# Attention with batches of four units, three score banks, and maxima through four single banks

**Profiler page.** The page is one execution under the profiler, slowest core; times in us unless marked ns, Lnnn a source line. Parts: engine busy times, 40 slices in busy tenths (PEclk is TensorE's granted clock), DMA queues, the critical chain, the costliest instruction groups (busy, mean ns, idle before and its releaser), DMA issues. The chain is left out here.

```text
span 5060.3 us, 91002 instructions
## 1 busy us (share of the span) xinstructions
PE 4845.9 (96%) x32156; PEld 3613.2 (71%) x32157; DVE 2860.4 (57%) x4683; ACT 2267.5 (45%) x4431; POOL 2346.6 (46%) x1775
## 2 busy tenths in 40 slices
PE   6999996899999999999998789999899999999999
PEld 4788885555555555555555578888799987689999
DVE  6222227778777777877773532222555548665444
ACT  4222224366666666666664322222444335444433
POOL 1545514178788788888874035443411106520000
PEclk8999997799999999999999989999999999999999
DMA  7223228433333333333334733232433322151110
GB/s 220 82 90 102 92 69 305 140 75 74 74 75 75 72 75 74 74 74 77 72 70 109 228 96 104 91 96 82 159 102 101 101 72 80 59 191 59 51 51 30
DMA packets 254012, 496.49 MB, mean 98 GB/s; under 512 B 31728, under 2 KB 86000, under 8 KB 253424
## 3 DMA queue, kind: packets, MB, share of 16 engines
q0 software_dynamic: 62656, 220.24, 18.8%
q1 hardware_dynamic: 191024, 271.73, 16.2%
HBM read 262.74 MB, written 121.63 MB: 76 GB/s over the span
## 5 line engine op out<-in xcount | busy, mean ns | idle before, releaser
L1442 DVE TENSOR_REDUCE attend_mx<-attend_am_ps 128x1 f32<-128x1024 f32 x1024 | 1215.5, 1209 | 361.6 <-PE attend_am_ps L1322 361.6
L1429 POOL TENSOR_TENSOR attend_pairs<-attend_pt 128x1024 f32<-128x1024 f32 x512 | 1261.7, 2465 | 307.2 <-ACT attend_pt L1413 306.7
L1413 ACT ACTIVATE attend_pt<-attend_sc_ps 128x512 f32<-128x512 f32 x2048 | 1113.3, 595 | 647.6 <-PE attend_sc_ps L1311 602.6
L1311 PE MATMUL attend_sc_ps<-attend_qst,attention_kst 98*128 98x512 f32 x2048 | 800.9, 432 | 7.1 <-ACT attend_pt L1413 7.1
L1322 PE MATMUL attend_am_ps<-attention_kst,attend_qst 96*128 96x512 f32 x2048 | 666.1, 408 | 12.3 <-DMA attend_qst<-q_parts 8.9
L1311 PEld LDWEIGHTS attend_sc_ps<-attend_qst,attention_kst 98*128 98x128 f32 x2048 | 345.0, 188 | 374.7 <-ACT attend_pt L1413 264.3
L1340 PE MATMUL attend_pv_ps<-attend_pt,attention_v 128*32 128x256 f32 x8192 | 549.2, 385 | 0.4 <-ACT attend_pt L1413 0.4
L718 DVE TENSOR_TENSOR expert_ac<-expert_gu_ps,expert_gl 128x512 f32<-128x512 f32 x144 | 99.7, 692 | 666.1 <-ACT expert_gl L682 666.1
L1322 PEld LDWEIGHTS attend_am_ps<-attention_kst,attend_qst 96*128 96x128 f32 x2048 | 391.6, 193 | 115.7 <-DVE attend_mx L1442 44.8
L1803 ACT ACTIVATE ffn_sg<-ffn_gu_ps,ffn_gs 128x256 f32<-128x256 f32 x352 | 167.1, 475 | 506.9 <-PE ffn_gu_ps L1724 503.4
L682 ACT ACTIVATE expert_gl<-expert_gu_ps 128x512 f32<-128x512 f32 x144 | 86.3, 599 | 676.5 <-PE expert_gu_ps L619 644.5
(11 more groups left out here) (346 smaller groups left out, 9256.4 us busy)
## 6 DMA issues: line engine op xcount, KB each, us to landing
attend_pairs<-attend_pairs POOLq DMA_DIRECT2D x192, 512.0 KB
weights_raw<-experts_dram POOLq DMA_DIRECT2D x76, 512.0 KB
ys<-expert_ob SPq DMA_DIRECT2D x144, 256.0 KB
attend_qst<-q_parts SPq DMA_DIRECT2D x192, 128.0 KB
yn<-route_yb SPq DMA_DIRECT2D x64, 256.0 KB
ffn_xb<-x SPq DMA_DIRECT2D x64, 256.0 KB
ffn_rb<-x SPq DMA_DIRECT2D x64, 256.0 KB
keyvalue_xb<-x SPq DMA_DIRECT2D x64, 256.0 KB, 2.8
```

The source lines that it names most:

```text
L1311: pe.matmul(sc[:, g, :], kst[0:KROWS + 2, b * S + kt * P:b * S + (kt + 1) * P], qst[0:KROWS + 2, k, hh:hh + 4, :], start=True, stop=True). ...
L1413: act.activation(pt[:, u % RING, g * 4 * P:(g + 1) * 4 * P], sc[:, g, :], ACT.Exp, scale=HD ** -0.5).then_inc(p_rdy, 1)
L1429: pool.tensor_tensor(pairs[:, j, :], pt[:, 2 * p % RING, :], pt[:, (2 * p + 1) % RING, :], ALU.add).then_inc(pair_rdy, 1)
L1442: dve.tensor_reduce(mx[:, u // 2, u % 2:u % 2 + 1], am[:, u % 2, :], AX.X, ALU.max).then_inc(mx_rdy, 1)
```

**Starting point.**

| | before |
|---|---|
| time, median of 3 | 5061.03 us (5059.96 to 5065.57) |
| the profiled execution | 5061.89 us, span 5060.3 us |
| attention's maximum matmuls, first and last start | 954.4 and 2673.2 us |
| PE busy in 1200 to 1400 us | 200.00 us of 200, granted clock 1.00 |
| DVE, ACT, POOL busy in that stretch | 158.93, 128.69, 161.70 us |

**Task.**

```python
q = (x @ q_w.T).reshape(b, s, HEADS, HEAD_DIM).transpose(0, 2, 1, 3)
k = x @ k_w.T
v = x @ v_w.T
scores = jnp.einsum('bhqd,bkd->bhqk', q, k) * SCALE
attn = jax.nn.softmax(scores.astype(jnp.float32), axis=-1).astype(q.dtype)
out = jnp.einsum('bhqk,bkd->bhqd', attn, v)
```

**Patch.** Batches hold four units instead of two. The scores go through three banks in turn instead of two; the maxima go through four banks of 512 columns in turn, with one DVE reduction for each bank, instead of two double banks with one reduction each for 1024 columns. Values and sums share one bank; it was one for each of the two halves. ACT copies values and sums to SBUF (`kept`), and DVE's reciprocals and products read them there. The turned maxima pass through one of the maxima's banks. Maxima run 24 units ahead instead of 32. In a batch, the sums now stand ahead of the values.

```diff
-BATCH = 2
+BATCH = 4
+SBANKS, MBANKS = 3, 4
+LEAD = 24
 RING = 8
-PAIRS = UNITS // BATCH
+PAIRS = UNITS // 2
...
-OUT_AT = 4
+KBLOCKS = S // (4 * P)
 PIECES = 4
-TURN_AT = 10
...
-        mx = mem.sb("mx", [P, HEADS, 2])
+        mx = mem.sb("mx", [P, HEADS, KBLOCKS])
...
-        sc = mem.ps("sc", [P, 2, 4 * P])
-        am = mem.ps("am", [P, 2, 8 * P])
-        pv = mem.ps("pv", [P, 2, 2, 2 * P])
+        kept = mem.sb("kept", [P, 2, 2, 2 * P])
+        sc = mem.ps("sc", [P, SBANKS, 4 * P])
+        am = mem.ps("am", [P, MBANKS, 4 * P])
+        pv = mem.ps("pv", [P, 2, 2 * P])
...
+        HALVES = 2 * N
+        BATCHES = N * UNITS // BATCH
+        PIECES_ALL = 2 * N * UNITS
+        HPIECES = 2 * QT
+        PER_HALF = QT // BATCH
+        SUMS = len(QUADS) + HPAIRS - 1 - QUADS[-1]
+        AHEAD = 2 * BATCH + SBANKS
+        def turn_due(c, i):
+            half, at = divmod(c + 2, PER_HALF)
+            return half if at == 0 and i == 3 and 0 <= half < HALVES else None
+        am_use = []
+        for c in range(-LEAD // BATCH, BATCHES):
+            for i in range(2 * BATCH):
+                if 2 * (c * BATCH + LEAD) + i < PIECES_ALL:
+                    am_use.append(("max", 2 * (c * BATCH + LEAD) + i))
+                if turn_due(c, i) is not None:
+                    am_use.append(("turn", turn_due(c, i)))
+        am_slot = {use: k for k, use in enumerate(am_use)}
...
+            for p in range(c * BATCH // 2, (c + 1) * BATCH // 2):
+                for lag in (LAG_QUAD, LAG_SUM):
+                    half, j = divmod(p - lag, HPAIRS)
+                    if 0 <= half < HALVES and (j in QUADS if lag == LAG_QUAD else j > QUADS[-1]):
+                        due.append((half, j))
             return due
...
-            maxima(0, 0, 0)
-            def step(n, k, i, b, nb):
-                more = not (isinstance(n, int) and n + 2 >= N)
-                maxima(n, k, 1)
-                sp.wait_ge(s_rdy, n * (2 * UNITS) + 2 * QT)
-                if more:
-                    load(n + 2, k, 0)
-                if nb is not None:
-                    maxima(n + 1, 1 - k, 0)
-                sp.wait_ge(s_rdy, n * (2 * UNITS) + 2 * UNITS)
-                if more:
-                    load(n + 2, k, 1)
-            rounds(sp, step)
+            maxima(0)
+            for x in range(HALVES):
+                if x + 1 < HALVES:
+                    maxima(x + 1)
+                if x + 4 < HALVES:
+                    sp.wait_ge(s_rdy, HPIECES * (x + 1))
+                    load(x + 4)
...
+            def am_bank(use):
+                k = am_slot[use]
+                if k >= MBANKS:
+                    kind, which = am_use[k - MBANKS]
+                    pe.wait_ge(mx_rdy if kind == "max" else mT_kept, which + 1)
+                return k % MBANKS
+            def score(s):
+                half, r = divmod(s, HPIECES)
+                n, h = divmod(half, 2)
+                kt, g = divmod(r, 2)
+                if r == 0:
                     pe.wait_ge(m_in[h], n * 32 + 32)
-                pe.wait_ge(p_rdy, n * (2 * UNITS) + (2 * u + g + 1))
+                pe.wait_ge(p_rdy, s + 1)
                 hh = h * HALF + g * 4
-                pe.matmul(sc[:, g, :], kst[0:KROWS + 2, b * S + kt * P:b * S + (kt + 1) * P], qst[0:KROWS + 2, k, hh:hh + 4, :],
+                o = (n // QT) * S + kt * P
+                pe.matmul(sc[:, s % SBANKS, :], kst[0:KROWS + 2, o:o + P], qst[0:KROWS + 2, n % 2, hh:hh + 4, :],
                           start=True, stop=True).then_inc(s_rdy, 1)
-            def maxi(n, k, i, b, u, g):
...
+            def maxi(a):
+                half, r = divmod(a, HPIECES)
+                n, h = divmod(half, 2)
+                hd, block = divmod(r, KBLOCKS)
+                if r == 0:
+                    pe.wait_ge(q_in[n % 2][h], (n // 2) * 48 + 48)
+                bank = am_bank(("max", a))
+                o = (n // QT) * S + block * 4 * P
+                pe.matmul(am[:, bank, :], qst[0:KROWS, n % 2, h * HALF + hd, :], kst[0:KROWS, o:o + 4 * P],
+                          start=True, stop=True).then_inc(am_rdy, 1)
+            def turn(half):
+                pe.wait_ge(ms_rdy, half + 1)
+                bank = am_bank(("turn", half))
+                pe.transpose(am[0:2 * HALF, bank, 0:P], msplit[:].rearrange("p s h -> p (s h)").bitcast(F32),
                              const["ident"][:]).then_inc(mT_rdy, 1)
-            def values(n, b, u):
-                h, kt = divmod(u, QT)
-                if kt == 0:
-                    pe.wait_ge(o_rdy, n * 2 + (h + 1))
-                    pe.wait_ge(mT_kept, n * 2 + (h + 1))
-                pe.wait_ge(p_rdy, n * (2 * UNITS) + (2 * u + 4))
+            def values(u):
+                half, kt = divmod(u, QT)
+                n = half // 2
+                pe.wait_ge(p_rdy, SBANKS + 2 * u + 2)
                 for j in range(4):
-                    ins = pe.matmul(pv[HD * j:HD * (j + 1), h, 0, :], v[:, b * QT + kt, :], pt[:, u % RING, 2 * P * j:2 * P * (j + 1)],
+                    ins = pe.matmul(pv[HD * j:HD * (j + 1), 0, :], v[:, (n // QT) * QT + kt, :], pt[:, u % RING, 2 * P * j:2 * P * (j + 1)],
                                     start=(kt == 0), stop=(kt == QT - 1), skip_group_check=True)
                 ins.then_inc(pv_rdy, 1)
             def sums(half, j):
-                h = half % 2
                 if j in QUADS:
                     pe.wait_ge(quad_in[QUADS.index(j)], 16 * (half + 1))
                     slot = j - 1
                 else:
-                    pe.wait_ge(pair_rdy, half * HPAIRS + (j + RING // 2 + 1))
+                    pe.wait_ge(pair_rdy, RING // 2 + half * HPAIRS + j + 1)
                     slot = j
                 for i in range(4):
-                    ins = pe.matmul(pv[HD * i:HD * (i + 1), h, 1, :], const["ones"][:, 0:HD], pairs[:, slot, 2 * P * i:2 * P * (i + 1)],
+                    ins = pe.matmul(pv[HD * i:HD * (i + 1), 1, :], const["ones"][:, 0:HD], pairs[:, slot, 2 * P * i:2 * P * (i + 1)],
                                     start=False, stop=(j == HPAIRS - 1), skip_group_check=True)
                 ins.then_inc(sum_rdy, 1)
...
-            for u in range(UNITS):
-                for g in range(2):
-                    maxi(0, 0, 0, 0, u, g)
-                if u == QT + TURN_AT:
-                    turn(0, 0)
-            for g in range(2):
-                score(0, 0, 0, 0, g)
-            def step(n, k, i, b, nb):
-                for p in range(PAIRS):
-                    if p * BATCH == TURN_AT:
-                        turn(n, 1)
-                    if p * BATCH == QT + TURN_AT and nb is not None:
-                        turn(n + 1, 0)
-                    u = p * BATCH
-                    for g in range(2):
-                        score(n, k, b, u + 1, g)
-                    if nb is not None:
-                        for m, g in ((u, 0), (u, 1), (u + 1, 0)):
-                            maxi(n + 1, 1 - k, i + k, nb, m, g)
-                    for g in range(2):
-                        if u + 2 < UNITS:
-                            score(n, k, b, u + 2, g)
-                        elif nb is not None:
-                            score(n + 1, 1 - k, nb, 0, g)
-                        if g == 0 and nb is not None:
-                            maxi(n + 1, 1 - k, i + k, nb, u + 1, 1)
-                    for m in (u, u + 1):
-                        values(n, b, m)
-                    for half, j in sums_due(n, p):
-                        sums(half, j)
-            rounds(pe, step)
-            for p in range(max(LAG_QUAD, LAG_SUM)):
-                for half, j in sums_due(N, p):
-                    sums(half, j)
+            for c in range(-LEAD // BATCH, BATCHES):
+                if c == 0:
+                    for s in range(SBANKS):
+                        score(s)
+                for i in range(2 * BATCH):
+                    a, s = 2 * (c * BATCH + LEAD) + i, 2 * c * BATCH + SBANKS + i
+                    if a < PIECES_ALL:
+                        maxi(a)
+                    if turn_due(c, i) is not None:
+                        turn(turn_due(c, i))
+                    if c >= 0 and s < PIECES_ALL:
+                        score(s)
+                if c < 0:
+                    continue
+                half, at = divmod(c, PER_HALF)
+                if at == 0 and half:
+                    pe.wait_ge(vals_kept, half)
+                if at == 1 and half:
+                    pe.wait_ge(sums_kept, half)
+                for done, j in batch_sums(c):
+                    sums(done, j)
+                for u in range(c * BATCH, (c + 1) * BATCH):
+                    values(u)
+            pe.wait_ge(vals_kept, HALVES)
+            for done, j in batch_sums(BATCHES):
+                sums(done, j)
...
-            def step(n, k, i, b, nb):
-                for u in range(UNITS):
-                    for g in range(2):
```

(214 more changed lines are left out.)

**After the run.** The edit saved 1.8% of the run time.

| | before | changed |
|---|---|---|
| time, median | 5063.3 us (5059.96 to 5066.34, 4 runs) | 4974.51 us (4966.49 to 4977.11, 4 runs) |
| ratio to before, 95% interval | | 0.9822 [0.9805, 0.9839] |
| span of the profiled execution | 5060.3 us | 4974.1 us |

The kernel became 89 us faster. The first maximum matmul starts at 956.6 us (954.4 before) and the last sums at 2641.8 us (2730.1 before): that stretch fell from 1775.7 to 1685.2 us, by 90.5 us, so all of the gain lies in the attention stage (the spans differ by 86.2 us; the 4 us between the two are of the size by which runs of one kernel differ).

A forecast was written before the change was run, and what follows sets the result against it. The prediction took the order of matmuls on never-idle TensorE to bound the attention stage: 5061 - 90 (turns) + 30 (ACT) - 3 (fill) = about 5000 us, range 4970 to 5045; faster by over 0.2% 0.83, slower 0.10.

The forecast's parts named there:

- main mechanism: Attention stage: TensorE is never idle, so the order on it counts; batches of four halve its turns between kinds of matmul.
- What a turn costs: TensorE, attention stage: 0.17 us at the values and 0.18 at the scores; 0.35 us saved per four units, at best 90.
- The loss to ACT: Scores in a batch of four: the eighth waits for the fifth exponential, about 0.1 us per batch, 30 us in all.
- The third bank: Score banks: with three, only the eighth score's wait for the fifth exponential remains, about 0.1 us per batch.
- The fill: Start of the attention stage: 24 units ahead instead of 32 shorten it by a few us, 3 us in the sum.
- DVE late in the batch with the split: Second rival: DVE falls behind in batches that also split maxima, bringing about 5050 us; no chance of its own given.
- Maxima too late for their scores: Strongest rival: maxima arrive 6 us after their copy; 2 us waiting in each of 64 halves, 5125 us; no own chance.

**Why the prediction was right, and where its sum was off.**

- **Forecast 5000 us, measured 4974.5 us.** The direction and the main mechanism held: TensorE is never idle in this stage (busy in 1300.00 of the 1300 us from 1200 to 2500), and what counts is how often it turns between full-width matmuls (scores, maxima) and column-tiled ones (values, sums). Main cause: half as many turns, because values now follow after four units and not after two. With the two-unit order alone put back, and all else as changed, the kernel took 5051.3 us, 77 of the 89 us, and the time for a half (16 units: eight of the sixteen heads of one query tile) went from 25.88 to 27.07 us; it was 27.05 before. The Trainium skill, page "TensorEngine Tiling (Array Packing)", section "Key Properties", says that a change of the tiling mode drains TensorE. The trace fits: at a turn no weight load starts for 0.36 to 0.41 us and no semaphore is behind it. Whether the drain itself or the weight load that can't run ahead costs the time, no run here separates.
- **What a turn costs: right.** The forecast was 0.35 us for each pair of turns saved (0.18 at the scores, 0.17 at the values), 90 us in all. Two units between turns took 6.12 us for four units, four took 5.78: 0.34 us (0.20 and 0.14), 87 us over 256 batches.
- **The loss to ACT: the step that failed.** The forecast had the eighth score wait for the fifth exponential, 0.1 us per batch, 30 us in all. That comes out with 2.28 / 4 = 0.57 us for an exponential, read from a batch in which ACT followed the arrival of the scores. When scores come every 0.47 us, eight exponentials take 4.03 us, 0.49 us each, and the sixteen matmuls start 0.23 us apart throughout. The loss was nil. By the page "ScalarE: Activation LUTs" of the Trainium skill, section "What ACT_TABLE_LOAD costs", back-to-back ACTIVATEs overlap; the trace agrees (records of 0.60 us, 0.49 us apart).
- **The third bank: underrated.** The prediction treated it as a remedy that leaves a small rest. With two banks and batches of four the kernel took 5152 us, 90 us slower than the kernel before although it makes half as many turns. The new banks bring nothing like that by themselves (with two units between turns two units took 3.06 us instead of 3.11, the batch in which the maxima are transposed gave that back with 2.43 us for scores and maxima instead of 2.06, and the half was the same as before), but the third score bank is the condition for the longer batch. The 0.05 us are not in the forecast's sum. They fit waits of the kernel before, whose score weight loads were held 0.19 us by ACT twice in such a batch; no run took the third bank or the four maximum banks out of the two-unit order.
- **The fill: mis-sized.** The forecast was 3 us; from the first maximum to the first score it fell by 11.9, from 40.5 to 28.6 us. With maxima 32 units ahead again this stretch took 38.0 us and the kernel 8.5 us more, so most of it is the lead. The maxima of eight units that move out of the fill cost nearly nothing in the loop, because the units at the end, which have none, run no faster: before, the last 32 units took 56.9 us (2673.2 to 2730.1), 1.78 us each, against 1.69 in the loop. There the score weight loads wait for ACT's exponentials.
- **DVE late in the batch with the split: happened, and small.** It was named as a rival that would bring the time to 5050 us. The batch in which the maxima are transposed takes 4.48 us for its scores and maxima instead of 3.92; less the 0.07 us of before this is about 0.5 us per half, 31 us in all. With DVE's reciprocal moved out of the batch in which it splits the maxima, the kernel took 4959.5 us, 15.0 us less: half of the 31. Of the 0.29 us that such a batch still loses then, 0.11 stand at the transposition itself and 0.18 where two maxima behind it wait for DVE.
- **Maxima too late for their scores: did not happen.** The forecast named this as the strongest way to a slower kernel, with some 6 us from the maxima's copy to the scores that need them. The copy starts at 1623.52 us, the first score of that half at 1629.78 us, and no matmul around it waits.

The account over a half: before 8 x 3.11 + 5 x 0.42 = 26.98 us, changed 4 x 5.78 + 5 x 0.44 = 25.32 us, a gain of 1.66; the batch in which the maxima are transposed gives back about 0.5 (25.88 - 25.32 = 0.56, against 0.07 before). That leaves 1.17 us, 75 us over 64 halves; with the 11.9 us of the fill 87 us, against 90.5 us in the traces.

That the time fell into the range of 4970 to 5045 us was in part luck. The 30 us that the forecast gave to ACT did not come, and some 31 us in the batch in which the maxima are transposed, where the forecast had DVE's lateness only as a rival, took their place. What remains of the difference is the shorter fill (9 us more than forecast) and some 20 us inside the batches, 4 x (6.22 - 5.78) us per half instead of 4 x 0.34, less the slower sums. The kernel with DVE relieved in that batch, at 4959.5 us, is already outside the range.

**What to carry to other kernels.**

Count how often TensorE changes between full-width and column-tiled matmuls: each pair of changes cost 0.34 us here even with nothing to wait for, so group by kind as far as the buffers between the engines reach. A longer group needs its own depth of banks; check the pace of the consumer in a stretch where it is never starved, not where it merely follows its producer. The engine that is close behind (DVE) should have its extra work spread so that no batch gets two extras at once.

**What the runs showed of the hardware.**

- Where a wait for a bank or a turn lasts so long that a matmul starts together with its weight load, its successor starts 0.33 us after it instead of 0.23 (1622.46 to 1622.79): the wait is paid for by a further 0.10 us. After a shorter hold it was less (1617.89 to 1618.14, 0.25 us, with the reciprocal moved). With two score banks TensorE's score weight loads were held 134.3 us by ACT in 600 us.
- Exponentials of 128x512 have records of 0.60 us, but they follow one another every 0.49 us; maximum reductions of 128x512 have records of 0.68 us and follow every 0.60 us.
- The product of values and reciprocals (128x256) took 622 ns on the mean with both inputs in SBUF, and 415 ns before with one in PSUM (the memory with the banks, into which TensorE writes); the cause wasn't looked into, and it is off TensorE's path.
